# GpSimd takes the first 320 columns of the even drive in 31 of 48 scan pairs

## The diff under test

GpSimd computes columns 0 to 319 of an even drive, after its own odd drive of the pair before and once the even scan of the pair before is done; VectorE computes columns 320 to 783 of it. A new semaphore, front_r, counts these fronts; VectorE's even scan waits for it, and so does the load that replaces the B row. The list of pairs leaves out those with m = 0 (the first two of each third) and those where GpSimd would have taps to build beside it. By the code it has 31 pairs: 6, 7, 8, 11, 12, 15, 19, 20, 23 to 31 and 34 to 47.

```diff
+FRONT = 320
+FRONTED = [p for p in range(1, NP) if PAIRS[p][1] != 0 and all(p - 1 != at // 2 for places in KERNEL_AT for at in places)]
...
+        front_r = sig("drive_front", len(FRONTED))
...
                     sp.wait_ge(drive_r.sem, drive_r.at(i, 4 * q + 2 + e + 1))
+                    if e == 0 and 2 * q + 1 in FRONTED:
+                        alone()
+                        sp.wait_ge(front_r.sem, front_r.at(i, FRONTED.index(2 * q + 1) + 1))
                     load_b(b, src)
...
-                    tt(drive[:, j % 2, :], du[:, 2 * s + r, :], Bb[:, b % BSLOTS, :], ALU.mult).then_inc(drive_r.sem, 1)
+                    cols = slice(FRONT if j // 2 in FRONTED else 0, L)
+                    tt(drive[:, j % 2, cols], du[:, 2 * s + r, cols], Bb[:, b % BSLOTS, cols], ALU.mult).then_inc(drive_r.sem, 1)

                 def scanning(j):
+                    if j % 2 == 0 and j // 2 in FRONTED:
+                        v.wait_ge(front_r.sem, front_r.at(i, FRONTED.index(j // 2) + 1))
...
+            def front(i, p):
+
+                s, m, r = PAIRS[p]
+                b = 2 * (p // 2)
+                pool.wait_ge(b_ld[b % BSLOTS].sem, b_ld[b % BSLOTS].at(i, 16 * (b // BSLOTS + 1)))
+                pool.wait_ge(state_r.sem, state_r.at(i, 2 * p - 1))
+                pool.tensor_tensor(drive[:, 0, 0:FRONT], du[:, 2 * s + r, 0:FRONT], Bb[:, b % BSLOTS, 0:FRONT], ALU.mult).then_inc(front_r.sem, 1)
+
             def scan(i, *between):
                 for j in range(1, NU, 2):
                     driving(i, j)
+                    if j // 2 + 1 in FRONTED:
+                        front(i, j // 2 + 1)
                     go_on(between, j)
```

## The program it belongs to

```python
def step(h, inps):
    u_t, dt, B_t, C_t = inps
    dA = jnp.exp(dt[:, :, None] * A)                                # "decay"
    h = dA * h + (dt * u_t)[:, :, None] * B_t[:, None, :]           # "drive" is the second term
    y = jnp.einsum('bdn,bn->bd', h, C_t) + Dv * u_t
    return (h, y)
```

## The kernel as it stood

| what | us |
|---|---|
| median of 3 runs | 22498.1 |
| lowest and highest run | 22497.06, 22524.13 |
| span of the profiled execution | 22503.9 |
| VectorE (DVE) busy | 19251.1 (86%) |
| TensorE (PE) busy | 18818.0 (84%) |
| ScalarE (ACT) busy | 15624.5 (69%) |
| GpSimd (POOL) busy | 6356.1 (28%) |

### Profiler output for the unedited kernel

How to read it: one execution, slowest core, us unless ns; L and a number is a source line. 1 busy time by engine, 2 the same in 40 slices (tenths; PEclk the granted TensorE clock), 3 DMA queues, 4 the chain that set the end, 5 groups by cost and what they waited for, 6 DMA issues and landing times.

```text
span 22503.9 us, 334261 instructions
## 1 busy us (share of the span) xinstructions
PE 18818.0 (84%) x100834; PEld 6890.1 (31%) x100834; DVE 19251.1 (86%) x17938; ACT 15624.5 (69%) x21098; POOL 6356.1 (28%) x3909
## 2 busy tenths in 40 slices
PE   5888888888888888888888888888888888888887
PEld 1333333333333333333333333333333333333332
DVE  4888888888888888888888888888888888888887
ACT  3767777777677677776776777767767767777674
POOL 1222222222222222222222222222222222222222
PEclk8889898898898998988988889889889898898898
DMA  5555555555555555555555555545555555555552
GB/s 144 143 135 140 140 138 139 135 144 137 132 142 138 137 142 135 143 138 134 140 141 133 140 136 141 140 133 143 138 133 143 139 139 141 134 142 136 134 141 75
DMA packets 1418366, 3083.16 MB, mean 137 GB/s; under 512 B 207812, under 2 KB 786696, under 8 KB 1407859
## 3 DMA queue, kind: packets, MB, share of 16 engines
q1 hardware_dynamic: 1372146, 2992.85, 51.6%
q10 hardware_dynamic: 44032, 64.26, 1.1%
HBM read 2796.25 MB, written 221.51 MB: 134 GB/s over the span
## 4 chain that ended last, share of the span: by engine, by line
issue 67%; POOL 15%; PE 8%; DVE 5%; ACT 4%; DMA 1%; POOLq 0%; ACTq 0%; SPq 0%; DVEq 0%
POOL drive L1576 13%; PE bank L575 3%; DVE state L1381 3%; PE state_sum L575 2%; PE pair L575 2%; POOL taps L1563 2%; ACT work L920 1%; DVE drive L1237 1%; PE scan_sum L575 1%; ACT L920 0%; ACT decay_even L920 0%; DVE work L1237 0%; ACT du L920 0%; DVE prod L1237 0%; ACT decay L920 0%
## 5 line engine op out<-in xcount | busy, mean ns | idle before, releaser
L1576 POOL TENSOR_TENSOR drive<-du,Bb 128x784 f32<-128x784 f32 x3072 | 5689.7, 1852 | 15638.6 <-DVE drive L1237 15638.6
L575 PE MATMUL state_sum<-state,fold 128*64 128x392 f32 x24576 | 5610.5, 585 | 1052.4 <-DVE state L1381 1029.9
L1381 DVE TENSOR_TENSOR_SCAN state<-decay_even,drive 128x784 f32<-128x784 f32 x3072 | 5500.2, 1790 | 128.4 <-ACT decay_even L920 17.6
L1381 DVE TENSOR_TENSOR_SCAN state<-decay,drive 128x784 f32<-128x784 f32 x3072 | 5473.3, 1782 | 0.2 <-POOL drive L1576 0.2
L920 ACT ACTIVATE decay_even<-delta,alog 128x784 f32<-128x784 f32 x3072 | 2821.6, 918 | 3240.8 <-DVE state L1381 3224.0
L1237 DVE TENSOR_TENSOR prod<-state_sum,Cb 128x784 f32<-128x784 f32 x3072 | 2950.6, 960 | 1906.4 <-PE state_sum L575 1902.4
L575 PE MATMUL scan_sum<-prod,fold 128*64 128x392 f32 x12288 | 2990.4, 568 | 1500.0 <-DVE prod L1237 1493.9
L575 PEld LDWEIGHTS state_sum<-state,fold 128*64 128x64 f32 x24576 | 1706.4, 154 | 4427.8 <-issue 2288.4
L575 PE MATMUL bank<-rep,taps 120*32 120x392 f32 x30720 | 2973.9, 514 | 96.1 <-ACT image L920 33.8
L920 ACT ACTIVATE decay<-delta,alog 128x784 f32<-128x784 f32 x3072 | 2890.3, 941 | 115.6 <-issue 72.7
L1237 DVE TENSOR_TENSOR drive<-du,Bb 128x784 f32<-128x784 f32 x3072 | 2943.0, 958 | 18.9 <-DVE work L1237 11.9
(11 more groups left out here) (169 smaller groups left out, 17504.8 us busy)
## 6 DMA issues: line engine op xcount, KB each, us to landing
Bb<-bc_rows SPq DMA_DIRECT2D x3072, 392.0 KB, 4.4
rep<-expanded_images SPq DMA_DIRECT2D x3840, 168.0 KB
Cb<-bc_rows SPq DMA_DIRECT2D x3072, 196.0 KB, 3.6
expanded_images<-image SPq DMA_DIRECT2D x1152, 112.0 KB, 2.5
rep<-conv_in_images SPq DMA_DIRECT2D x1152, 112.0 KB, 3.9
dwo<-in_pww SPq DMA_DIRECT2D x65, 1152.0 KB, 7.3
conv_in_images<-image SPq DMA_DIRECT2D x384, 112.0 KB, 3.2
xc<-xc ACTq DMA_DIRECT2D x384, 98.0 KB, 2.6
```

Of the source, the lines that this page charges most:

```text
L575: return pe.matmul(out, lhsT, rhs, start=start, stop=stop)
L1381: v.tensor_tensor_scan(state[:, j % STATES, :], DP[:, 0:L] if j % 2 == 0 else decay[:, j // 2 % DECAYS, :], drive[:, j % 2, :], 0.0, ALU.m ...
L1576: pool.tensor_tensor(drive[:, j % 2, :], du[:, 2 * s + r, :], Bb[:, b % BSLOTS, :], ALU.mult).then_inc(drive_r.sem, 1)
```

## Expected

VectorE was taken as busiest (19251.1 of 22503.9 us), with PE close behind and products waiting for it. Of 650 us shed, 40% kept gives 260 us less, so 22240 us, range 22000 to 22450.

## On the chip

The edit saved 0.55% of the run time.

| what | before | after |
|---|---|---|
| median, us | 22498.1 | 22374.4 |
| lowest and highest of 5 runs each, us | 22449.4, 22538.8 | 22358.7, 22399.0 |
| ratio after to before, 95% interval | | 0.9945 [0.9929, 0.9961] |
| span of the profiled execution, us | 22503.9 | 22362.4 |
| VectorE busy, us | 19251.1 | 18678.0 |

The account below looks back on a forecast made before the run.

Parts of the forecast that it names:

- 0.33 us of each drive would go: VectorE's even drives, 784 to 464 columns: about 0.33 us less each, 1984 times, 650 us if all lay on the path.
- The fixed part that it assumed: VectorE's even drive: about 0.14 us of its 958 ns was assumed not to shrink with the columns.
- GpSimd has the room: GpSimd after its odd drive: a front takes about 0.75 us, done about 3 us before the next even scan needs it.
- neither engine would slow visibly: VectorE's product beside GpSimd's front: neither slows visibly, as a 320-column taps product took 0.72 us beside a 0.95 us product.
- about 40% would be kept: All fronted pairs, weighted: about 40% of the 650 us shed stays as gain, 260 us.
- three stretches: Profile stretches from 11162, 11205 and 11248, whose VectorE and PE busy times were used to judge how much is kept.
- The one in which VectorE was busiest: Stretch from 11205, VectorE busy 40.30 of 43 us and PE 33.45: most of what is shed should be kept.
- The one in which TensorE was busy 40.5 of 43 us at the full clock: Stretch from 11162, PE busy 40.53 at clock 1.00: little of what is shed should be kept.
- The one in which VectorE waited for others' results: Stretch from 11248, VectorE busy only 32.33: about a third to a half of what is shed should be kept.
- The way to the other side: All shed returns as PE waits; products beside fronts take 30 ns more: 60 us, 22560 us; slower by over 0.2%: chance 0.09.

## Review

### Why the prediction was right in direction and missed the size by half

The main cause: VectorE shed 666 us of even drive and got 432 us of it back as idle time, 282 us of that as products waiting for state_sum, which TensorE folds from a pair's two states (2184.8 us instead of 1902.4), and 87 us as a new pause where the loop over samples jumps back. Another 73 us went into slower odd scans. What was left is 141 us between the two profiled executions and 124 us between the medians. A front, below, is the 320 columns of one even drive that GpSimd took over. At twelve of a sample's 31 fronts the next product behind the shortened drive was waiting for state_sum already; at nine of them the 3.02 us shed per sample came back as 3.19 us of longer waits, about 204 us in all. These nine waits grew in each kernel with the shorter drives, also with GpSimd's part left uncomputed, and did not with the new semaphores alone.

- That 0.33 us of each drive would go, 650 us in all: right, 336 ns and 665.8 us. The fixed part that it assumed, 0.14 us of the 958 ns, came out too: a drive of 464 columns took 623 ns, which leaves 137 ns.
- That GpSimd has the room: right. A front took 0.87 us instead of the 0.75 forecast, was done at least 2.2 us before the next even scan, and no even scan stood waiting for one.
- That neither engine would slow visibly: right for the product (961 ns, 960 before), wrong for the odd scan, 1805 ns on average instead of 1782. Where the product does not wait, the front reaches into the odd scan, and 773 of the 3072 odd scans took about 1876 ns. With the fronts left uncomputed the odd scans were back at 1781 ns, and the kernel took 22320.0 instead of 22374.4 us: the fronts' work beside VectorE, these scans included, cost 54 us by the medians and about 65 by the ratios.
- **That about 40% would be kept: this step failed; 19% were (124 of 666 us).** The forecast read three stretches, all from pair 23 on, and gave their share to the whole sample. In the two traces it held from pair 23 to 46: 7.39 us shed per sample, 3.05 kept, 41%. In pairs 0 to 22 nine fronts shed 3.02 us per sample and nothing was kept: the products there waited 2.74 us more; where the timeline was read, other matmuls stood ahead of the fold in TensorE's order. Those products waited 17.38 of the 30.05 us of a sample before the change already, and that could have been read. How the loss is split between the stretches is not firm: with the same 48 repeated waits left out of both kernels pairs 0 to 22 kept 1.06 us and pairs 23 to 46 kept 1.43, with half of the folds left out of both it was -1.45 and 3.63. All three comparisons have pairs 0 to 46 keep 2.2 to 3.0 of 10.42 us shed, not 40%.
- The single stretches did not behave as forecast either, only their sum. The one in which VectorE was busiest (40.3 of 43 us, about pairs 29 to 34) was to keep most and kept 0.44 of 1.34 us. The one in which TensorE was busy 40.5 of 43 us at the full clock (about pairs 23 to 28) was to keep little and kept 0.23 of 2.02: right. The one in which VectorE waited for others' results (about pairs 35 to 40) was to keep a third to a half and kept 1.46 of 2.02; 0.90 of that is pair 35 alone, in which the granted clock rose from 0.73 to 0.98.
- The pause was not in the forecast at all. VectorE now reaches the jump with less work still under way, and the jump takes about 4 us instead of 2.9; pair 47 lost 1.18 us per sample. In the other two comparisons pair 47 lost 1.37 and 1.31 us. With all semaphores of the change and none of its work the kernel took 22649.6 us, 0.63% [0.46, 0.80] more than before, 143 us that the forecast put at nothing. If that kernel is taken as the base, the moved work was worth about 265 us, 40% of what was shed, and the step that failed is this one alone. The runs do not settle it: against the same base the early fronts alone gained 30 us and the late ones 72, and these do not add up to 265.
- The way to the other side, 30 ns more for each product beside a front: did not come, it was 1 ns.

What stays open is how much of the gain and loss in single stretches is the change and how much is where TensorE's low clock falls. With fronts only up to pair 31 the kernel was 0.56% slower than before, with fronts only from pair 34 on 0.30% slower, with both 0.55% faster; and with the very same work, but waits dropped or moved on VectorE, it was 0.20% and 0.32% faster instead of 0.55%. With the same waits dropped from both kernels the change was worth 26 us, with half of the folds dropped from both 70 us, instead of 124. In pairs 35 to 40 these kernels took between 41.66 and 43.86 us per sample, and the granted clock there lay between 0.92 and 0.85, lower where they were slower. That the clock places the time there is read from the traces; no run held the clock fixed. That a shorter drive ahead of a waiting product comes back as wait is shown for nine fronts, and that contention is not the cause is shown by the run without GpSimd's work. That TensorE's order of work sets the end of those waits is read from the timeline; a run meant to relieve TensorE took only 57 us of its busy time away and settles nothing.

### What to carry to other kernels

Before work is taken off the busiest engine, go through the whole period and ask of each place which engine its next wait is for: what is shed ahead of a wait for another engine that has no gap comes back as a longer wait. An engine's busy share in a stretch does not answer this, and a share kept in some stretches is not the share of the others. A loop's jump costs time that may lie hidden beneath work still under way, and a faster engine uncovers it; so a gain of half a per cent should be measured with the signals alone and with the waits placed in another way, before it is put down to the work that moved.

### What the runs showed of the hardware

- The jump back. VectorE's first instruction at the top of the loop started 2.94 us after its branch before the change, and 3.80 to 4.03 us in the kernels with the new semaphore, also where VectorE's loop had the old 635 instructions. The Trainium skill's page "Runtime: NRT & Kernel Launch", section "Instruction fetch mechanics", states that a taken branch to a target outside the instructions held has to fetch them before execution goes on; the delay of 2.94 us after each branch agrees with it. On average a packet of the queue that carries instructions ended about 1.5 us before that first instruction in every kernel; it started 1.0 us after the branch without the new semaphore and 1.8 to 2.2 us after it with it. Why it starts later is open.
- GpSimd beside VectorE. Timeline of the change, a pair in which the product does not wait:

```profile
7725.12 0.95 DVE L1244 TENSOR_TENSOR prod<-state_sum,Cb 128x784 f32<-128x784 f32 x1
...
7725.35 0.87 POOL L1594 TENSOR_TENSOR drive<-du,Bb 128x320 f32<-128x320 f32 x1
7725.98 1.88 DVE L1391 TENSOR_TENSOR_SCAN state<-decay,drive 128x784 f32<-128x784 f32 x1
```

  and the same pair with the front left uncomputed:

```profile
7687.35 0.95 DVE L1244 TENSOR_TENSOR prod<-state_sum,Cb 128x784 f32<-128x784 f32 x1
7688.21 1.78 DVE L1391 TENSOR_TENSOR_SCAN state<-decay,drive 128x784 f32<-128x784 f32 x1
```

  The product, which reads state_sum from PSUM and C from SBUF, is not slowed; the odd scan, which reads decay and drive from SBUF, takes 0.1 us longer when the front still runs at its start. The Trainium skill's page "SBUF — State Buffer", section "Who interferes with whom", states that a VectorE instruction with two SBUF inputs contends with a GpSimd instruction that reads SBUF, and that one with at most one such input, outside the 2-port perf modes, does not; the odd scan and the product agree.
- TensorE's clock. The trace has it at 1.2 or 2.4 GHz, and it fell after stretches in which TensorE waited for VectorE: in pair 32, after a wait of 3.01 us per sample in pair 31 in both kernels, the granted share of full speed was 0.68 before and 0.53 after. With no work moved at all, the new semaphores alone went with 210 us more of TensorE's busy time for the same matmuls, at a granted share of 0.883 instead of 0.894.
